# Householder steps on one core: the tail's operations in another order, a column scaled by two reciprocals at once, and an earlier lead product

### What is the reference?

```python
def _L0_gnn_ref(features, A, W1, b1, W2, b2):
    deg = jnp.sum(A, axis=0) + jnp.sum(A, axis=1) - jnp.diagonal(A)
    d_inv_sqrt = jnp.where(deg > 0, jax.lax.rsqrt(deg), 0.0)
    L_norm = d_inv_sqrt[:, None] * (jnp.diag(deg) - A) * d_inv_sqrt[None, :]
    _, U = jnp.linalg.eigh(L_norm)
    agg = jnp.einsum('mn,bnd->bmd', U.T, features)
    h = jax.nn.relu(agg @ W1 + b1)
    return jnp.einsum('nm,bmd->bnd', U, h @ W2 + b2)
...
x = _layernorm(x + _L0_gnn_ref(x, adj, ...), axis=-1)
x = _layernorm(x + _L1_gnn_ref(x, adj, ...), axis=-1)   # graph layers and windowed LSTMs
```

### Which lines change?

The lead product (`lead_column`) comes right behind half the absolute value, in the second half too, where it stood behind the doubled root. In the tail of a step the first product with TensorE's result (vy) comes first in both halves, then z_low. The column a_low is scaled by rh and inb in one operation; the product of the two reciprocals (gain) is gone, in the second half also its product with vy, and there the next column is now made from a_gain and vy.

```diff
--- before.py
+++ after.py
@@ -1299,8 +1299,8 @@
 
                     def lead_column(place):
 
-                        t = place if t0 == 0 else 1
-                        if place < t0:
+                        t = place + t0
+                        if t == T:
                             return
                         if t == t0:
                             dve.wait_ge(erow_ready, j - k)
@@ -1313,7 +1313,7 @@
 
                     reflector(j, lead_column)
                 at_inb = hh.n
-                gain, low_a = sc[odd][:, 6:7], a_low[odd][:, ts]
+                low_a = a_low[odd][:, ts]
 
                 def first_product():
 
@@ -1336,39 +1336,34 @@
                     V.scalar_tensor_tensor(out=AE[:, ts, here_a(j + 1)], in0=left, scalar=by, in1=z_low[:, ts],
                                            op0=ALU.mult, op1=ALU.subtract).then_inc(a_ready, 1)
 
+                def scaled_column():
+
+                    dve.wait_ge(rh_ready, n)
+                    dve.wait_ge(low_a_ready, n)
+                    hh.post(V.tensor_scalar(a_gain[:, ts], low_a, rh, inb, ALU.mult, ALU.mult))
+
+                first_product()
+                at_vy = hh.n
+                hh.wait(at_inb)
+                low_part()
                 if t0 == 0:
-                    dve.wait_ge(rh_ready, n)
-                    hh.wait(at_inb)
-                    hh.post(V.tensor_tensor(gain, rh, inb, ALU.mult))
-                    at_gain = hh.n
-                    low_part()
-                    dve.wait_ge(low_a_ready, n)
-                    hh.wait(at_gain)
-                    hh.post(V.tensor_scalar(a_gain[:, ts], low_a, gain, None, ALU.mult))
-                    first_product()
+                    scaled_column()
                     hh.wait(hh.n)
                     next_column(a_gain[:, ts], vy)
                     lead_terms()
                     hh.wait(hh.n)
                     hh(V.tensor_scalar(vp, vc, nb, vy, ALU.mult, ALU.add))
                 else:
-                    first_product()
-                    at_vy = hh.n
-                    dve.wait_ge(rh_ready, n)
-                    hh.wait(at_inb)
-                    hh.post(V.tensor_tensor(gain, rh, inb, ALU.mult))
-                    low_part()
-                    at_low = hh.n
                     lead_terms()
-                    hh.wait(at_low)
-                    hh.post(V.tensor_tensor(gain, vy, gain, ALU.mult))
+                    at_vc = hh.n
+                    scaled_column()
                     at_gain = hh.n
-                    hh.wait(at_low + 1)
+                    hh.wait(at_vc)
                     hh.post(V.tensor_scalar(vp, vc, nb, vy, ALU.mult, ALU.add))
-                    dve.wait_ge(low_a_ready, n)
+                    at_vp = hh.n
                     hh.wait(at_gain)
-                    next_column(low_a, gain)
-                    hh.wait(hh.n)
+                    next_column(a_gain[:, ts], vy)
+                    hh.wait(at_vp)
                 dve.wait_ge(p_ready, n)
                 dve.wait_ge(vh_ready, n)
                 V.scalar_tensor_tensor(out=AE[:, ts, N + 2 * i + 1], in0=v_half[odd][:, ts], scalar=vp,
```

### What does the profiler show before the change?

One profiled execution on the slowest core, in us unless ns is written; L12 is line 12 of the kernel. 1 busy time (PEld: TensorE's weight loads), 2 busy tenths in 40 slices (PEclk: granted clock), 3 DMA queues, 4 the chain that ended last, 5 costly groups with the idle time before them and its releaser, 6 DMA issues.

```text
span 1957.4 us, 25941 instructions
## 1 busy us (share of the span) xinstructions
PE 1373.9 (70%) x5346; PEld 1068.6 (55%) x5346; DVE 1516.6 (77%) x9492; ACT 752.3 (38%) x2159; POOL 212.9 (11%) x871
## 2 busy tenths in 40 slices
PE   4777777877777676767776133311669899999996
PEld 4666666666666666666665022200546657575845
DVE  5887887887888788888787999999966656565646
ACT  2333333333333333333332223322503556666565
POOL 2111111111111112111112100000030000000000
PEclk7555555555555555555555556555989999999998
DMA  5000000000000000000000000000000000000000
GB/s 144 1 1 1 1 1 1 1 1 1 2 1 1 1 1 1 1 1 1 1 1 1 1 0 1 1 1 0 1 1 0 1 1 22 0 22 0 6 16 22
DMA packets 13360, 12.66 MB, mean 6 GB/s; under 512 B 768, under 2 KB 10144, under 8 KB 13216
## 3 DMA queue, kind: packets, MB, share of 16 engines
q1 hardware_dynamic: 13216, 11.23, 2.1%
HBM read 7.03 MB, written 4.19 MB: 6 GB/s over the span
## 4 chain that ended last, share of the span: by engine, by line
DVE 55%; PE 36%; issue 5%; ACT 3%; DVEq 0%; POOL 0%; ACTq 0%; POOLq 0%
PE bank L1102 14%; PE bank L893 8%; DVE rowD L1470 4%; DVE wk L1307 3%; PE bank L852 3%; PE bank L1112 3%; DVE AE L1336 3%; DVE sc L1326 3%; DVE q L1484 2%; DVE xst L1264 2%; DVE sc L1233 2%; DVE sc L1290 2%; DVE sc L1353 2%; DVE sc L1321 2%; DVE H_row L1238 2%
## 5 line engine op out<-in xcount | busy, mean ns | idle before, releaser
L852 PE MATMUL bank<-ident,AE 128*128 128x128 f32 x383 | 148.4, 457 | 207.9 <-DVE AE L1336 200.1
L620 ACT ACTIVATE v_raw<-I_tile,AE,NB 128x1 f32<-128x1 f32 x382 | 133.7, 381 | 237.1 <-DVE NB L1240 237.1
L903 PE MATMUL bank<-AE,yc 128*128 128x2 f32 x764 | 203.8, 360 | 29.4 <-DVE yc L1264 12.9
L613 ACT ACTIVATE sc<-sc 128x1 f32<-128x1 f32 x254 | 51.5, 203 | 430.6 <-DVE sc L1290 430.6
L903 PEld LDWEIGHTS bank<-AE,yc 128*128 128x128 f32 x764 | 182.0, 319 | 64.0 <-DVE yc L1264 44.0
L893 PEld LDWEIGHTS bank<-AE 128*128 128x128 f32 x764 | 182.5, 319 | 58.9 <-DVE AE L1374 58.9
L893 PE MATMUL bank<-AE 128*128 128x2 f32 (+31 forms) x764 | 198.7, 382 | 8.6
L852 PEld LDWEIGHTS bank<-ident,AE 128*128 128x128 f32 x383 | 60.2, 198 | 229.4 <-DVE AE L1336 221.6
L986 PE MATMUL bank<-dx,pair_bf 128*128 128x448 bf16 (+1 forms) x54 | 26.2, 485 | 219.5 <-DVE dx L1436 219.5
L1250 DVE CUSTOM_DVE_ANT_0 xst<-AE,bank 128x256 f32<-128x256 f32 (+7 forms) x382 | 114.9, 326 | 55.5 <-PE bank L852 52.1
L907 PE MATMUL bank<-yc,I_tile 128*128 128x1 f32 x508 | 146.2, 357 | 12.6
(11 more groups left out here) (495 smaller groups left out, 3279.6 us busy)
## 6 DMA issues: line engine op xcount, KB each, us to landing
out_dram<-xs SPq DMA_DIRECT2D x16, 256.0 KB, 2.4
adj_sb<-in_adj_dram SPq DMA_DIRECT2D x1, 256.0 KB, 2.8
b_bc<-in_L_gnn_b_dram SPq DMA_DIRECT2D x2, 64.0 KB, 4.0
W1s<-in_L_gnn_W_dram SPq DMA_DIRECT2D x1, 64.0 KB, 2.5
W2s<-in_L_gnn_W_dram SPq DMA_DIRECT2D x1, 64.0 KB, 2.4
Wg0s<-in_L_gnn_Wg_dram SPq DMA_DIRECT2D x1, 64.0 KB, 2.3
Wg1s<-in_L_gnn_Wg_dram SPq DMA_DIRECT2D x1, 64.0 KB, 2.2
bg_bc<-in_L_gnn_bg_dram SPq DMA_DIRECT2D x1, 64.0 KB, 4.5
```

The source lines that it names most:

```text
L620: ins = nc.scalar.activation(v_raw[odd][:, t:t + 1], I_[:, t, lead:lead + 1], ACT.Identity, bias=AE[:, t, here_a(j):here_a(j) + 1], scale=nb)
L852: ins = nc.tensor.transpose(banks[j % 2][:, t * P:(t + 1) * P], AE[:, t, here_a(j):here_a(j) + 1].to_broadcast([P, P]), ident[:])
L903: ins = nc.tensor.matmul(banks[odd][:, N:N + 2], yc[odd][:, 0, t:t + 1].to_broadcast([P, P]), AE[:, t, place:place + 2], start=(t == t0), ...
```

### How fast was the old version?

| what | before |
|---|---|
| median of three runs | 1958.2 us |
| the profiled execution, its own time | 1959.1 us |
| the profiled execution, its span | 1957.4 us |
| VectorE busy | 1516.6 us (77%) |
| TensorE busy (matmul) | 1373.9 us (70%) |
| ScalarE, GpSimd busy | 752.3 us (38%), 212.9 us (11%) |
| chain that ended last, VectorE / TensorE | 55% / 36% |
| granted TensorE clock, mean | 0.654 |

### Faster or slower?

Run time went down by 1.1%.

The changed kernel takes 1937.94 us (1936.61 to 1939.16, 4 runs); beside it the kernel before took 1959.07 us, also the median of 4 runs. The ratio is 0.9891, 95% interval 0.9876 to 0.9907: 21.1 us faster.

A forecast was written before the change was run, and what follows sets the result against it. Each step was taken as bound by latency, VectorE's short operations and TensorE's products handing over to one another. About 23 us from the first half and 3 from the second gave 1932 us, 8 in 10 between 1922 and 1943.

The forecast's parts named there:

- The first half's size: First half, 124 steps not first in their panel: 0.23 us less late in a panel, 0.14 early, about 23 us in all.
- The reason behind it: First half, late in a panel: vy at 0.11 us after the reciprocal, then z_low, a_gain, next column at 605.42 instead of 605.65.
- the 0.19 us from z_low to a_gain: First-half tail: a_gain was put 0.19 us after z_low, as in the trace before the change (605.01 to 605.20).
- a second term: First-half tail: the next column was put 0.23 + 0.04 us after a_gain.
- five operations between the reciprocal and the next column: First half before the change: five operations in a row were counted in the 0.98 us from the reciprocal to the next column.
- The second half's gain: Second half, 122 steps: one product fewer against a moved lead product, net 0.02 us gained per step, 3 us.
- the 0.1 us for the product that goes: Second-half tail: removing one product of 0.15 us was to be worth about 0.1 us at the next column.
- the cost of the moved lead product: Second half, doubled root to H: without the lead product between, H waits the full 0.22 + 0.04, costing about 0.08 us.
- The lead product's move: Second half: the lead product, filling 0.17 us between doubled root and H, moves ahead of it, costing about 0.08 us.
- The way to slower: TensorE's product later than it seems, z_low and a_gain no longer hidden, second half losing 0.08: about 1968 us; slower 0.03.

### Why was the prediction right, and where a step of it missed?

The main cause of the 21.1 us: in the first half, the way from the reciprocal of NB to the next column of the matrix fell from 0.98 us to between 0.73 (late in a panel) and 0.84 (early), on a chain in which every step waits for that column. The first half went from 601.6 to 579.1 us.

Most of that can be had from the waits alone. In the kernel before, two operations of each first-half step (the product of the reciprocals and the scaling of a_low by it) stand behind two waits, and the wait that ends last comes second. With only these two pairs exchanged, so that it comes first, the half took 585.65 us: 16.0 of the 22.5 us, with no operation removed or moved. With the column scaled by both reciprocals in one operation, vy (the operation that takes TensorE's product of y) left where it was and the wait that ends last first, the half took 583.6 us, 2.0 less; about half of these 2.0 us lies in a few single steps, and a typical step is only 0.01 us shorter. With vy put first as well, as in the change, it took 579.1 us, another 4.5. The parts overlap: vy put first alone, with two scaling operations and the waits as before, gained 12.7 us in the half, since vy then fills the first of the two gaps. From there to the change it is 9.8 us, 0.08 per step. An estimate puts 0.06 to 0.07 of it down to the second pair of waits (a gap of 0.11 us instead of 0.04 to 0.05). No run had vy first, two scaling operations and both pairs in the good order, so what the operation less adds there is not shown.

- **The first half's size was right.** Forecast were 0.23 us per step late in a panel and 0.14 early, 23 us in all; measured were 0.25, 0.13 to 0.14, and 22.5 us. That TensorE's product of y holds vy early in a panel showed as said: vy starts 0.03 to 0.04 after that product ends. The four first steps of the panels, left out of the sum, lost 1.5 us; the other steps gained 24.0.
- **The reason behind it was only partly right.** The prediction took the 0.19 us from z_low to a_gain (the scaled column) as the price of an operation. Of it, 0.06 belonged to a badly ordered pair of waits (a gap of 0.11 us between the end of the product of the reciprocals and the start of a_gain): in the new order a_gain starts 0.13 after z_low, and with the waits alone exchanged in the kernel before 0.14. It also took the 0.26 from the reciprocal to the product of the reciprocals as it stood, without asking why the product starts 0.11 after the reciprocal ends; with the waits exchanged it starts 0.04 after. The prediction hit the sum because a second term erred the other way, which was luck: the column scaled by two scalars takes 0.28 us, not 0.23, so the next column comes 0.32 after a_gain starts, not 0.27. It also counted five operations between the reciprocal and the next column; there were four (the product of the reciprocals, z_low, a_gain and vy).
- **The second half's gain did not come.** Forecast was a gain of 0.02 us per step, put at 3 us, though 0.02 over 122 steps is 2.4; measured was a loss of 0.8 us. The mis-sized term is the 0.1 us for the product that goes: the tail from vy to the next column won only 0.03 (0.90 to 0.87). In the row of operations the product of the reciprocals and its product with vy had held the next operation back by 0.07 and 0.12 us, and the one operation that replaces them holds it back by 0.19. The other term, the cost of the moved lead product, was forecast at 0.08 and measured at 0.05 (half the absolute value to NB, 0.57 to 0.62).
- **The lead product's move was judged by its cost alone.** The prediction left out what it gives: with the lead product put back behind the doubled root and all else as changed, TensorE's product of the lead column ends too late for the new tail, vc (the operation that takes it) starts 0.05 us later, and most second-half steps lose 0.03 us instead of 0.02.
- **The way to slower did not happen.** It supposed that TensorE's product of y comes later than it seems; late in a panel it ends 0.04 us after the reciprocal starts, where the trace of before had 0.07. Only the first step of each first-half panel loses, 0.3 us in the second to fourth, because there z_low and a_gain no longer run ahead of that product; with vy put back behind them these three steps lost nothing.

The time, 1937.94 us, is 5.9 us above the forecast of 1932 and inside 1922 to 1943. About 4 us of that is the second half.

The Trainium skill, in VectorE: DVE Perf Modes, section The DRAIN you can't avoid, reports that a semaphore after each of eight copies cost nothing over one at the end, and its section Rules for kernel authors advises to minimise the number of operations, not semaphores. Here the number of semaphores was left alone, and their order counted: the same operations with two pairs of waits exchanged took 16.0 us off the first half, while one operation less per step, with its waits in good order, took 2.0 us more. On this chain the measurement puts the order of the waits before the count of operations. The skill's Perfetto Trace Analysis, section Identifying Dependency Chains, says that an instruction that waits on several engines may have separate semaphore instructions put in front of it. No row here shows such instructions, and why the order of the waits counts stays open.

### What carries over to other kernels?

On a chain of short dependent VectorE operations, look at the gap between the end of an operation and the start of the one that waits for it: where it is 0.11 us instead of 0.04 and two waits stand in front, try the wait that ends last first, before any operation is fused away: here that alone gave 15.9 us. Price an operation by the distance to the next start in its place, not by its busy time: the one with two scalar columns held the next back by 0.19 us, as much as the two that it replaced in the second half. And an operation that another engine feeds can fill a place where the engine waits in any case: vy put behind the reciprocal gave 12.7 us alone. It costs where, as in the first step of a panel, the operations pushed behind it had been running for free.

### What did the runs show of the hardware that was not expected?

- The order of two waits in front of a VectorE operation: with the wait that ends last standing first, the operation started 0.04 to 0.05 us after the end of what it waited for; with it second, 0.11 us after. The wait in front of it had been satisfied 0.07 us earlier (rh), 0.9 us earlier (y_low) or in the step before (a_low). It was so for a two-tensor product, a scaling by a column and z_low. Exchanging two pairs into the good order took the first half from 601.6 to 585.65 us; exchanging one pair into the bad order, in the kernel with the single scaling operation alone, took it from 583.6 to 592.0.
- The scaling by two columns takes 0.28 us on 128x2 and lets the next operation start 0.19 after it; by one column, 0.22 to 0.23 and 0.12 to 0.14.
